# A graph layer's aggregation with a ring of eight 2 MB slots, a second accumulator and graded last loads

### Which function is being tuned?

```python
h = relu(layernorm(x))                 # x: 8192 x 64, float32
deg = sum(adj, axis=1)                 # adj: 8192 x 8192, float32, 268 MB
nb_agg = adj @ h / max(deg, 1.0)
out = x + relu(concat([h, nb_agg], axis=1) @ W.T)   # W: 64 x 128
```

### What was edited?

The ring is eight slots of 2 MB, each filled by one transfer of 128 rows of 16 KB. The host's arrays stay as they are; a row of 16 KB now takes in what were two partitions' rows of two pieces, so that the order of adj's columns over the partitions differs and `proj` is computed in that order (`project`). The last group has another order again, and a second projection (`project_last`) is made for it in the middle of the seventh group, into `x_t` and a new buffer. x, h and proj share one buffer outside the ring, and the squares go to `acc`. The first four slots of a group are summed into `lead`, the rest into `acc`. Four pieces of a group (slots 8 and 9 of 16) go to `deg` directly, two of each half. The last half's loads are four of 2 MB, seven of 1 MB, one of 512 KB and two of 256 KB; its last four pieces are folded at half width. The diff is cut: removed functions stand in the listing above, and blank lines and declarations are left out.

```diff
-    SLOT = adj.shape[3]
+    PIECE = adj.shape[3]
     NG, _, C = out.shape
...
     PARTS = adj_parts.shape[0]
     PC = C // PARTS
-    DIRECT_PART = 1
+    S = 2
+    SLOTS = RING // S
+    CHUNK = S * PIECE
+    NP = adj.shape[0] * RING // (NG - 1)
+    NCH = NP // S
+    TP = NT // NP
+    TL = NT // RING
     LEAD = 4
+    DIRECT = (8, 9)
...
+    def by_group(a):
+        a = a.rearrange("(g r) (j s) p c -> g (r j) (s p c)", r=NP // RING, s=S)
+        return a.rearrange("g j (q e) -> g j q e", q=P)
+    chunks = by_group(adj)
+    chunks_ahead = by_group(adj[NP // RING:])
+    last_chunks = adj_parts.rearrange("r (j s) p c -> r j (s p c)", s=S).rearrange("r j (q e) -> r j q e", q=P)
...
+        ring = sb("ring", [P, RING * PIECE])
+        acc = sb("acc", [P, PIECE])
+        lead = sb("lead", [P, PIECE])
         proj = sb("proj", [P, NT * D])
+        proj_more = sb("proj_more", [P, NT * D // 2])
...
+        xh = proj
+        sq = acc
...
+        x_banks = [x_tr, [agg, deg]]
+        p2_banks = [h_tr, p_mm]
...
+        def piece(j):
+            return ring[:, j * PIECE:(j + 1) * PIECE]
...
+        TAIL = ([(2 * i * PIECE, 2 * PIECE) for i in range(4)] + [(i * PIECE, PIECE) for i in range(8, RING - 1)]
+                + [((RING - 1) * PIECE, PIECE // 2), ((RING - 1) * PIECE + PIECE // 2, PIECE // 4),
+                   ((RING - 1) * PIECE + 3 * PIECE // 4, PIECE // 4)])
+        tail_landed = [sem(f"tail_landed{i}") for i in range(len(TAIL))]
+        PART_DIRECT = (11, 12)
+        TAIL_DIRECT = (7, 8)
+        CLOSED = RING - 4
...
+                sp.dma_start(xh[:, c * CW:(c + 1) * CW], x[:, c * CW:(c + 1) * CW]).then_inc(x_landed[c], 16)
+            for k in range(SLOTS):
+                sp.dma_start(slot(k), chunks[0, k]).then_inc(slot_landed[k], 16)
+            def reload(g, k, src):
+                sp.wait_ge(pieces_used, g * NP + (k + 1) * S)
+                sp.wait_ge(pieces_added, g * NP + (k + 1) * S)
+                sp.dma_start(slot(k), src).then_inc(slot_landed[k % SLOTS], 16)
+            with sp.Fori(0, LAST - 1) as g:
+                for k in range(NCH):
+                    ahead = k + SLOTS
+                    reload(g, k, chunks[g, ahead] if ahead < NCH else chunks_ahead[g, ahead - NCH])
+            for k in range(NCH):
+                ahead = k + SLOTS
+                reload(LAST - 1, k, chunks[LAST - 1, ahead] if ahead < NCH else last_chunks[0, ahead - NCH])
+            for i, (at, width) in enumerate(TAIL):
+                m = at // CHUNK
+                if at % CHUNK == 0:
+                    sp.wait_ge(pieces_used, WHOLE + (m + 1) * S)
+                    sp.wait_ge(pieces_added, WHOLE + (m + 1) * S)
+                sp.dma_start(ring[:, at:at + width],
+                             last_chunks[1, m][:, at % CHUNK:at % CHUNK + width]).then_inc(tail_landed[i], 16)
...
+                act.wait_ge(pieces_used, used)
...
+            act.wait_ge(out_stored, 16 * (LAST - 1))
+            for f in range(CH * BPC):
+                act.wait_ge(projected_last, f + 1)
+                at = f * C
+                dst = x_t[:, at:at + C] if at < HALF else proj_more[:, at - HALF:at - HALF + C]
+                nc.scalar.copy(dst, p2_banks[f // 2 % 2][f % 2][:, :]).then_inc(proj_last_ready, 1)
...
                 dve.wait_ge(x_landed[c], 16)
                 m = neg_mean[:, c * CT:(c + 1) * CT]
-                step(nc.vector.tensor_reduce(m, view(x_n, c), AX.X, ALU.add))
+                step(nc.vector.tensor_reduce(m, view(xh, c), AX.X, ALU.add))
                 step(nc.vector.tensor_scalar(m, m, -1.0 / D, None, ALU.mult))
-                nc.vector.tensor_tensor(view(h_n, c), view(x_n, c), over_features(neg_mean, c),
+                dve.wait_ge(x_transposed, (c + 1) * BPC)
+                nc.vector.tensor_tensor(view(xh, c), view(xh, c), over_features(neg_mean, c),
                                         ALU.add).then_inc(centred, 1)
...
+            def accumulate(to, so_far, js, before, past=0):
+                for i, j in enumerate(js):
+                    fresh = so_far is not acc and so_far is not lead
+                    if not fresh:
+                        dve.wait_ge(pieces_added, before)
+                    grown = 1 + fresh + (past if i == len(js) - 1 else 0)
+                    nc.vector.tensor_tensor(to[:, :], so_far[:, :], piece(j), ALU.add).then_inc(pieces_added, grown)
+                    before, so_far = before + grown, to
+            def open_group(g, before):
+                for k in range(LEAD):
+                    dve.wait_ge(slot_landed[k % SLOTS], landed(g, k))
                     if k == 0:
+                        accumulate(lead, piece(0), of_slot(0)[1:], before)
+                    else:
+                        accumulate(lead, lead, of_slot(k), before + k * S)
+            def rest_of_group(g, before):
+                for k in range(LEAD, NCH):
+                    if k in DIRECT:
                         continue
...
+                    dve.wait_ge(slot_landed[k % SLOTS], landed(g, k))
+                    if k == LEAD:
+                        dve.wait_ge(acc_read, g + 1)
+                    accumulate(acc, lead if k == LEAD else acc, of_slot(k), before + k * S,
+                               past=S * len(DIRECT) if k + 1 == DIRECT[0] else 0)
             def finish(n, width, columns):
                 tmp, here = tmp_sb[:, 0:width], x_t[:, columns]
-                dve.wait_ge(deg_ready, n + 1)
+                dve.wait_ge(acc_read, n + 2)
...
+            open_group(0, 0)
+            with dve.Fori(0, LAST - 1) as g:
+                rest_of_group(g, g * NP)
+                open_group(g + 1, g * NP + NP)
                 finish(g, C, bass.ts(g, C))
...
+            rest_of_group(LAST - 1, (LAST - 1) * NP)
+            open_group(LAST, WHOLE)
+            finish(LAST - 1, C, slice((LAST - 1) * C, LAST * C))
+            done, so_far = WHOLE + LEAD * S, lead
+            for m in range(LEAD, SLOTS):
+                dve.wait_ge(slot_landed[m], landed(LAST, m))
+                if m == LEAD:
+                    dve.wait_ge(acc_read, LAST + 1)
+                for j in of_slot(m):
+                    if j in PART_DIRECT:
+                        continue
+                    past = len(PART_DIRECT) if j + 1 == PART_DIRECT[0] else 0
+                    accumulate(acc, so_far, [j], done, past)
+                    done, so_far = done + 1 + past, acc
+            dve.wait_ge(tail_landed[0], 16)
+            accumulate(lead, piece(0), [1], done)
+            dve.wait_ge(tail_landed[1], 16)
+            accumulate(lead, lead, [2, 3], done + 2)
+            finish(LAST, PC, slice(LAST * C, LAST * C + PC))
+            done, so_far = done + 4, lead
+            for i, (at, width) in enumerate(TAIL):
+                here = [j for j in range(at // PIECE, (at + width) // PIECE) if j not in TAIL_DIRECT]
+                if not here or not 4 <= here[0] < CLOSED:
+                    continue
+                dve.wait_ge(tail_landed[i], 16)
+                if so_far is lead:
+                    dve.wait_ge(acc_read, LAST + 2)
+                past = len(TAIL_DIRECT) if here[-1] + 1 == TAIL_DIRECT[0] else 0
+                accumulate(acc, so_far, here, done, past)
+                done, so_far = done + len(here) + past, acc
+            assert done == WHOLE + RING + CLOSED
+            half = lead[:, 0:PIECE // 2]
+            quarter, other = lead[:, 0:PIECE // 4], lead[:, PIECE // 4:PIECE // 2]
+            for i, (at, width) in enumerate(TAIL):
+                if at < CLOSED * PIECE or width < PIECE // 2:
+                    continue
+                dve.wait_ge(tail_landed[i], 16)
+                for first in range(at, at + width, PIECE // 2):
+                    mine = ring[:, first:first + PIECE // 2]
+                    if first == CLOSED * PIECE:
+                        continue
+                    if done == WHOLE + RING + CLOSED:
+                        before = ring[:, first - PIECE // 2:first]
+                    else:
+                        before = half
+                        dve.wait_ge(pieces_added, done)
+                    nc.vector.tensor_tensor(half, before, mine, ALU.add).then_inc(pieces_added, 1)
+                    done += 1
+            dve.wait_ge(pieces_added, done)
+            nc.vector.tensor_tensor(quarter, quarter, other, ALU.add).then_inc(pieces_added, 1)
+            assert done + 1 == FOLDED
+            finish(LAST + 1, PC, slice(LAST * C + PC, NG * C))
...
+            by_chunk = h_t[:, :].rearrange("k (m q s) -> k m q s", q=P, s=S)
+            by_last = h_t[:, :].rearrange("k (m a u b s) -> k m a u b s", a=S, u=TL // 2, s=S, b=P // S)
             def project(c):
                 for b in range(BPC):
                     pe.wait_ge(h_t_ready, c * BPC + b + 1)
                     if c >= 1:
                         pe.wait_ge(proj_ready, (c - 1) * BPC + b + 1)
```

(172 more changed lines are left out.)

47 lines of the change are left out of this document (17 added, 30 removed).

### What does the profiler show before the change?

One profiled execution on the slowest core, in us unless ns is written; L12 is line 12 of the kernel. 1 busy time (PEld: TensorE's weight loads), 2 busy tenths in 40 slices (PEclk: granted clock), 3 DMA queues, 4 the chain that ended last, 5 costly groups with the idle time before them and its releaser, 6 DMA issues.

```text
span 668.6 us, 7577 instructions
## 1 busy us (share of the span) xinstructions
PE 557.7 (83%) x2738; PEld 197.1 (29%) x2738; DVE 585.6 (88%) x313; ACT 24.7 (4%) x43; POOL 1.1 (0%) x9
## 2 busy tenths in 40 slices
PE   1899989978898789877898779977789778986994
PEld 0733323312232222211232212311223212353652
DVE  6899979999799976999589994999949999597894
ACT  4610000000000000000000000000000000000000
POOL 0000000000000000000000000000000000000000
PEclk9999989999999999999999999999999999999998
DMA  8999999999999999999999999999999999999980
GB/s 340 422 420 421 421 422 423 422 422 422 423 423 422 422 423 422 423 421 423 423 421 423 423 422 423 421 424 422 422 423 422 422 423 421 422 420 422 422 364 8
DMA packets 39065, 272.82 MB, mean 408 GB/s; under 512 B 4625, under 2 KB 4881, under 8 KB 6289
## 3 DMA queue, kind: packets, MB, share of 16 engines
q1 hardware_dynamic: 37440, 270.55, 97.3%
q10 hardware_dynamic: 1616, 2.16, 0.9%
HBM read 270.60 MB, written 2.10 MB: 408 GB/s over the span
## 4 chain that ended last, share of the span: by engine, by line
SPq 38%; DVE 33%; DMA 17%; issue 5%; PE 5%; ACT 1%; DVEq 0%
SPq L143 37%; DVE acc L303 27%; DMA ring<-adj 12%; DMA ring<-adj_parts 4%; PE deg L401 2%; DVE tmp_sb L312 2%; PE agg L393 1%; PE x_tr L416 1%; PE p_mm L363 1%; DMA ring<-x 1%; DVE ring L256 1%; DVE neg_mean L254 1%; SPq L141 0%; DVE tmp_sb L315 0%; DVE tmp_sb L318 0%
## 5 line engine op out<-in xcount | busy, mean ns | idle before, releaser
L393 PE MATMUL agg<-ring,proj 128*64 128x512 f32 (+1 forms) x2304 | 471.9, 550 | 73.0 <-DMA ring<-adj 58.2
L303 DVE TENSOR_TENSOR acc<-acc,ring 128x2048 f32<-128x2048 f32 x215 | 492.8, 2292 | 11.3
L393 PEld LDWEIGHTS agg<-ring,proj 128*64 128x64 f32 x2304 | 156.6, 136 | 384.2 <-issue 202.9
L303 DVE TENSOR_TENSOR acc<-ring 128x2048 f32<-128x2048 f32 x9 | 20.6, 2291 | 53.7 <-PE deg L401 53.7
L401 PE MATMUL deg<-ring,ones 128*64 128x512 f32 (+1 forms) x200 | 43.7, 561 | 3.3 <-DMA ring<-adj 3.3
L222 ACT COPY agg_sb<-agg 128x512 f32<-128x512 f32 (+1 forms) x9 | 4.8, 539 | 623.2 <-PE agg L393 623.2
L312 DVE RECIPROCAL tmp_sb<-tmp_sb 128x512 f32<-128x512 f32 (+1 forms) x9 | 27.0, 2997 | 0.3
L401 PEld LDWEIGHTS deg<-ring,ones 128*64 128x64 f32 x200 | 13.8, 137 | 30.3 <-issue 20.5
L416 PE MATMUL x_tr<-h_t,w 128*128 x18 | 11.3, 714 | 13.0 <-DVE acc L303 13.0
L401 PE MATMUL deg<-acc,ones 128*64 128x512 f32 (+1 forms) x88 | 19.9, 589 | 0.0
L352 PE MATMUL h_tr<-ident,ring 128*128 128x128 f32 x32 | 5.1, 313 | 9.5 <-DVE ring L276 9.5
(11 more groups left out here) (27 smaller groups left out, 46.7 us busy)
## 6 DMA issues: line engine op xcount, KB each, us to landing
ring<-adj SPq DMA_DIRECT2D x224, 1024.0 KB, 26.7
ring<-adj_parts SPq DMA_DIRECT2D x32, 1024.0 KB, 27.4
ring<-x SPq DMA_DIRECT2D x4, 512.0 KB, 5.8
out<-x_t ACTq DMA_DIRECT2D x7, 256.0 KB, 7.1
out<-x_t ACTq DMA_DIRECT2D x2, 128.0 KB, 4.3
w<-w ACTq DMA_DIRECT2D x4, 16.0 KB, 6.2
```

The lines of the kernel that those rows point to most:

```text
L303: nc.vector.tensor_tensor(acc[:, :], so_far, ring[:, k % RING, :], ALU.add).then_inc(pieces_added, through)
L393: last = nc.tensor.matmul(agg[half * D:(half + 1) * D, 0:width], proj[:, at * D:(at + 1) * D], piece(k)[:, t, half, :], start=(at == 0), s ...
```

### How long did it take before?

| | before |
|---|---|
| device time, median of 3 runs | 672.09 us (670.73 to 672.3) |
| span of the profiled execution | 668.6 us |
| TensorE matmul busy | 557.7 us, 83% |
| VectorE busy | 585.6 us, 88% |
| VectorE adds into acc (L303), one | 2.29 us, 224 of them |
| DMA queue of the loads | 270.55 MB, 97.3% of 16 engines' span |
| HBM traffic over the span | 408 GB/s |
| median from issue to landing, 1 MB load | 26.7 us |

### What was predicted before the run?

The prediction took the loads to bound the kernel, with VectorE and TensorE partly idle. From 672.1 us it took 9.8 for the end and 6 for the stream, giving 656.3; it predicted 656 us, range 648 to 665.

### Faster or slower?

| | before | after |
|---|---|---|
| device time, median | 671.41 us (670.61 to 672.3, 4 runs) | 655.14 us (655.08 to 655.2, 4 runs) |
| span of the profiled execution | 668.6 us | 653.4 us |
| traffic between 20 and 640 us | 261.58 MB, 422 GB/s | 265.14 MB, 428 GB/s |
| packets in all | 39065 | 21503 |
| TensorE / VectorE busy | 83% / 88% | 86% / 86% |

What follows compares the result with a forecast made beforehand.

Steps and rivals of the forecast that it cites:

- a faster stream of loads: Over 636 us of streaming: the same bytes in half as many packets, assumed 1%, 6 us less, between none and 10.
- a shorter stretch after the last of them: From the last load's arrival to the span's end: 18.6 us falls to 8.3, less 0.5 taken off, so 9.8 us less.
- a second estimate: In the stream: closing half the gap from 422 GB/s to the 435 ceiling would be worth about 10 us.
- the small loads: At the end: 0.5 us taken off the 10.3 us removed, leaving 9.8.
- the assumption that the engines would have caught up when the last 256 KB land: At the end: VectorE should have caught up by then, leaving 8.3 us of matmuls, finishing steps, store and semaphores.
- the old end was VectorE's lag: At the end before the change: VectorE is behind, its eleven adds of 2.39 us running to 656.3 us.
- What was said to cost nothing: Off the path: the extra projection, 18 us of TensorE against 26.7 us, and the first reload; both fit, narrowly.
- The first reload: Near the start: waits for 2 MB, from about 40.2 us, while the first 16 MB last until about 42.
- The way to a slower kernel that was named: Coarser slots starve the stream: 1.5 us in each of eight groups, 12 at the second projection; 686 us; slower 0.07.

### Why was the prediction right?

The forecast was 656 us (648 to 665), faster; measured were 655.14. Two causes were named, a faster stream of loads and a shorter stretch after the last of them, and both are there. The sizes were off in opposite directions: 6 us were forecast for the stream and it gave 8.5 to 8.9; 9.8 were forecast for the end and it gave 8.0 by the times, 6.9 by the traces. That the total came out within 1 us is partly luck.

**The main cause is the faster stream.** The adjacency now comes in rows of 16 KB instead of 8 KB, one row being what one descriptor of a load moves into one partition, and the rate rose from 422 to 428 GB/s. With loads of 1 MB in rows of 8 KB put back, the kernel took 664.0 us at 422 GB/s. With rows of 8 KB inside 2 MB transfers, which halves the transfers but not the rows, it took 664.6, also at 422. So the longer rows are worth 8.9 of the 16.3 us (8.5 by the ratios to the kernel before, which varied from 670.6 to 672.7 us between runs), and the number of transfers buys nothing. Each row costs its DMA engine some 8 ns beyond its bytes, an estimate: with 8 KB rows 1 MB takes 2485 ns, with 16 KB rows 2452, and each of the 16 engines then has four rows less. The forecast had assumed 1% of 636 us of streaming, 6 us, for want of a row that prices a packet. The mechanism was right and this term was too small.

The forecast also gave a second estimate, which it did not use: half of the gap from 422 GB/s to a ceiling closed, some 10 us. The Trainium skill (DMA: Bandwidth & Descriptors, "Where 436 GB/s comes from") puts that ceiling, at the SBUF ports, at 435 GB/s. The half was the forecast's own assumption; the trace shows 428 GB/s, which is about half of the gap, and no slice of it above 432. What remains is about the price of the remaining rows, by an estimate that no run tests: four of 8 ns less than 2452 ns would be 434 GB/s.

**The second cause is the shorter end.** From the last byte to the end of the span it was 17.2 us and is 10.3. With 8 KB rows in loads of 1 MB, so without the faster stream, the last byte came at 651.9 us, as in the kernel before (651.4), and the end was 10.3 us too; that kernel's ratio to before is 0.9881, 8.0 us. The forecast had 18.6 us before and 8.8 after (8.3 and 0.5 for the small loads). It put the old last byte at 650 where the fine cut shows 651.4. The step that failed is the assumption that the engines would have caught up when the last 256 KB land. Neither has. VectorE's folds end at 645.57, 2.5 us after the last byte at 643.1. TensorE is later still: it works without a pause from 623.3 us to the end, with two direct row sums (3.5 us), and from 638.9 to 641.3 the sum of `acc` and the root product (2.4 us), with the last three pieces still ahead of it. Its last row sum starts at 646.98, 3.9 us after the last byte.

With nearly all of the two direct row sums taken out (its last row sums are incomplete), the new kernel took 654.07, 1.1 us less; TensorE was then on time four pieces before the end and late again through the closing products, but VectorE's folds were only 0.3 us ahead of it, so both engines would have to be relieved to gain more. With the last 1 MB in one load and folded by VectorE, two runs took 655.2, as the new kernel, and two 656.7 and 657.2, for a reason that was not found. In the profiled one of 655.2 us TensorE waited 1.95 us for VectorE's extra fold: there the landing of the last piece did not matter, since both engines came to it later, and what the graded loads alone are worth stays open.

That the old end was VectorE's lag was right: with three instead of one of the pieces in each half of the last group summed by TensorE, the kernel before took 666.6 us, 5.4 us less by the ratio (4.0 between the two traces). So rebalancing the row sums is more than half of what the end had to give. How the rest, some 2.5 to 3 us, divides between the second accumulator, the half-width folds and the order of the closing matmuls was not taken apart.

**What was said to cost nothing did cost nothing.** The second projection, made for the other order of the last group, took 7.2 us of TensorE (542.39 to 549.55), not 18, in the middle of the seventh group, and the traffic stood at 428 to 429 GB/s in it. Here are the stretches of the changed kernel around it (PE busy, PEld, DVE, ACT, POOL, granted clock, DMA share, GB/s):

```profile
540.00:545.00 5.00, 5.00 (x60) 3.33 (x58) 4.69 (x3) 1.17 (x2) 0.00 (x0) 1.00 1.01 429
545.00:550.00 5.00, 5.00 (x88) 4.66 (x86) 4.69 (x3) 3.34 (x6) 0.00 (x0) 1.00 1.01 428
550.00:555.00 5.00, 5.00 (x26) 1.63 (x24) 4.71 (x3) 0.18 (x1) 0.00 (x0) 1.00 1.01 426
```

The forecast had priced its 128 instructions at some 0.14 us each; they took 7.2 / 128 = 0.06. The first reload, of 2 MB, was issued at 41.31 us and not at 40.2, still in time: the rate held 426 GB/s from 40 to 44 us. The way to a slower kernel that was named, slots of 2 MB that leave the stream without transfers, did not come about at any slice.

### What carries over to other kernels?

Where a kernel is bound by its loads and already moves 1 MB at a time over all partitions, look at the bytes of one contiguous row: twice the row gave 1.4% here, and twice the transfer with the same rows gave nothing. It is worth reordering the other operand for it, here `proj`, since any order of the contracted dimension will do if both operands share it.

At the end of a stream, compare each engine's last instructions with the last byte, cut finely, before shaping the last loads. Take work away from the engine that is latest, and stop when the next one is as late: here TensorE was 1.4 us later than VectorE, and that was all there was to gain from it alone.

### What did the runs show of the hardware that was not expected?

Loads into 64 partitions run at half the rate. The same 1 MB with the same 16 KB rows, but 64 of them into partitions 0 to 63 and then 64 into 64 to 127, moved 217 GB/s instead of 428, and the kernel took 1222 us. Some 14 such loads stood in the queue at any time (67.7 us from issue to landing at 217 GB/s, an estimate), for both halves in turn, and one did not fill the other's half. The profile gives no hint by itself: the queue's share of the engines reads 98.7% at 217 GB/s, as it reads 97.5% at 428. The Trainium skill (SBUF — State Buffer, "Door 1: The DMA port swizzle") says that partitions 0 to 63 reach eight of sixteen ports, with an asymptote of 218 GB/s. It also says (in "Can I just issue two DMAs to hit both halves?") that two transfers do not fill both halves, and measured 6% over a single one. The trace agrees with both, 217 GB/s. One of the four runs took only 1137.5 us, which for the same bytes is some 236 GB/s (an estimate), so a part of the second half can be had at times; why was not looked into.

The tail of a stream is ragged. In the last 2 to 3 us the traffic falls in steps from 422 GB/s (241, 155, 103, 52, 17), so the last byte comes some 2 us later than the mean rate would have it.

The granted clock of TensorE and the durations of its instructions did not tell the same at the start. In the changed kernel the clock read 0.66 of full speed on average from 10 to 20 us and 0.67 from 20 to 30, and 0.50, the lower of the levels 1.2 and 2.4 GHz, from 14 to 22; ahead of it TensorE had been busy for 4.7 of the first 10 us and then idle for 5.6 until 17.37. In the kernel before it read 1.00 up to 40 us, after 9.5 us of idleness until 16.67. But the first transposes after the idle stretch took the same time in both, and half of it later. First two rows of before, then two of after:

```profile
16.67 1.97 PE L352 MATMUL h_tr<-ident,ring 128*128 128x128 f32 x8 [9.47 <-DVE ring L276]
21.84 1.04 PE L352 MATMUL x_tr<-ident,ring 128*128 128x128 f32 x8
...
17.37 1.97 PE L440 MATMUL h_tr<-ident,proj 128*128 128x128 f32 x8 [5.58 <-DVE proj L309]
33.27 1.04 PE L440 MATMUL h_tr<-ident,proj 128*128 128x128 f32 x8
```

So TensorE was slow after its idle stretch in both kernels, and the 1.00 of the kernel before does not show it: compare like instructions too. In the changed kernel a second group was slow, 16 projection instructions in 3.50 us instead of 2.15; of the five other profiled kernels with the same start one shows this too (3.54 us) and four do not. The aggregation began at 35.80 to 37.47 us in the six profiled kernels with the new start and at 36.69 and 37.22 in the two with the old, so that it began 0.8 us later in the changed kernel's own profile (37.47 against 36.69) is no cost of the change. It was hidden behind the first 16 MB of loads in any case.
